# Cross-attention in four column groups, set-up in finer steps, and two text tiles weighted on ScalarE

## The diff under test

- Attention: scores of a group of four pairs of heads and of their leftover tile are all made first (`PT` holds five tiles), and `pv` is four rounds for a sequence. A round is eight float32 matmuls of 512 columns, each writing 32 output rows in a column group of its own; four go to the bank of outputs and four, with weights of ones, to a second bank, which receives the sum of each head already in the rows of that head. For the leftover tiles each matmul also reads a row group of 32. The copies of `attn_sum` and the matmuls of `attn_norm` are gone; VectorE inverts one bank and multiplies the other in. Both banks are held from the first round to the end.
- The values are placed once for all sequences instead of once for each.
- Set-up: splitting the keys and writing the ones become steps M that `ORDER` places; the load of `gpack` comes before the spreading of the keys, that of `vpack` after the experts' weights. The tables use fewer VectorE operations: rounding is fused, and the offset goes into the bias of the sine.
- Text layer, last two tiles of the last sequence: the four heads are scaled on ScalarE and summed by four matmuls with the identity, not by four VectorE operations and a transpose.
- `ORDER` is new throughout.

```diff
+def key_steps():
+
+    return [("k_split", 0, 0), ("ones", 0, 0)]
...
-    out += [("v_place", b, 0), ("x_bo", b, 0)]
+    out += ([("v_place", 0, 0)] if b == 0 else []) + [("x_bo", b, 0)]
     out += [("smax", b, t) for t in range(T)]
     out += [("smax_T", b, 0)]
-    for h in range(SC + 1):
-        if h < SC:
-            out.append(("score", b, h))
-        if h >= 1:
-            out.append(("pv", b, h - 1))
-        if h == NG + 1:
-            out.append(("attn_sum", b, 0))
-    out += [("attn_sum", b, 1), ("attn_norm", b, 0), ("o_proj", b, 0), ("ln_stats", b, "moe"), ("ln_apply", b, "moe"),
+    for g in range(2):
+        for n in range(NG):
+            out.append(("score", b, g * NG + n))
+            if g == 1 and n == 0:
+                out.append(("pv", b, 1))
+        out.append(("pv", b, 2 * g))
+    out += [("pv", b, 3), ("attn_sum", b, 0), ("attn_sum", b, 1), ("o_proj", b, 0), ("ln_stats", b, "moe"), ("ln_apply", b, "moe"),
...
+def summed(b, t):
+
+    return b == LAST and t >= HT_
...
-S H2 S H5 K H2 K W2 F2 W2 F W2 F W6 F H3 K H K2 H2 W K H2 K H18 K8 H W K H2 K H2 K3 H E10 H E6 H2 K E2 K H C2 K E6 K
...
+H S M S H K H3 K F H F H F3 M H4 K W K2 W K2 W6 K H K2 H K H2 K2 W H9 K H K H K H K4 W K H5 W4 K H E2 H E2 H2 K E5 H
...
-NPT = 2
+NPT = NG
+ROUNDS = 4
+
+
+def round_of(i):
+
+    return 2 * (i // NG) + (i % NG == NM)
...
-        if kind == "pv" and i % NG == 0:
-            held.add(take(("pv", b, 0, i // NG)))
+        if kind == "pv" and i == 0:
+            for g in range(2):
+                held.add(take(("pv", b, 0, g)))
...
-K_DVE = {"kgen_ang": ("y0", "x1", "x2", "x", "y1", "y2", "y"), "kgen_rot": ("e0", "e1", "e3", "e2"),
+K_DVE = {"kgen_ang": ("y0", "x1", "y1", "x", "y"), "kgen_rot": ("e0", "e1", "e2"),
...
-        VS = sb("VS", [P, 2, B, D])
-        VP = sb("VP", [P, 2, NG, GROWS])
+        VP = sb("VP", [P, B, 2, NM, 32])
+        VR = sb("VR", [P, B, 2, 32])
+        ZP = sb("ZP", [P, 2, 32])
+        ZL = sb("ZL", [P, 2, 32])
...
-            sp.dma_start(R2, r2pack.to_broadcast((P, R2N))).then_inc(r_in, 16)
+            sp.dma_start(R2[:, 0:R2_ALL], r2pack[:, 0:R2_ALL].to_broadcast((P, R2_ALL))).then_inc(r_in, 16)
+            sp.dma_start(R2[0:1, R2_ALL:R2N], r2pack[:, R2_ALL:R2N]).then_inc(r_in, 16)
+            sp.dma_start(G, gpack).then_inc(g_in, 16)
 
             for n, piece, rows in ((1, 0, (0, 1, 2)), (2, 1, (3, 4)), (3, 2, (5,))):
                 sp.wait_ge(k_pieces, n)
                 for p in rows:
                     sp.dma_start(KM[PROWS * p:PROWS * (p + 1)].rearrange("p j b k -> p j (b k)"),
                                  K3[:, piece].rearrange("p b k -> p (b k)")).then_inc(k_spread, 16)
-            sp.dma_start(V[:], vpack).then_inc(v_in, 16)
-            sp.dma_start(G, gpack).then_inc(v_in, 16)
...
+                    sp.dma_start(V[:], vpack).then_inc(v_in, 16)
...
-                    g, n = i // NG, i % NG
-                    dst = side[FILL[("pv", b, 0, g)][0]]
-                    if n == 0:
-                        free_for(pe, "pv", b, 0, g)
-                        pe.wait_ge(v_placed, b + 1)
-                    emptied(pe, "score", b, i)
-                    mm = pe.matmul(dst[0:GROWS, :], VP[:, g, n, :], PT[:, i % NPT, :], start=(n == 0), stop=(n == NG - 1))
-                    mm.then_inc(side_full[FILL[("pv", b, 0, g)][0]] if n == NG - 1 else pv_done, 1)
-                if kind == "attn_norm":
-
-                    dst, full = free_for(pe, kind, b, i)
-                    for g in range(2):
-                        pe.wait_ge(rz_ready, 2 * b + g + 1)
-                        mm = pe.matmul(dst[64 * g:64 * g + 64, :], cc("spread")[64:GROWS, :], ZR[g][64:GROWS, :],
-                                       start=True, stop=True)
-                    mm.then_inc(full, 1)
+                    g, rest = i // 2, i % 2
+                    if i == 0:
+                        for n in range(2):
+                            free_for(pe, "pv", b, 0, n)
+                        if b == 0:
+                            pe.wait_ge(v_placed, 1)
+                            emptied(pe, "setup_v", 0, 0, 4)
+                    for n in range(NM, NG) if rest else range(NM):
+                        emptied(pe, "score", b, NG * g + n)
+                    for n, vr in enumerate((ZL, VR)):
+                        dst = side[FILL[("pv", b, 0, n)][0]]
+                        for q in range(NM):
+                            c = slice(32 * q, 32 * q + 32)
+                            if rest:
+                                mm = pe.matmul(dst[c, :], vr[c, b, g, :] if n else vr[c, g, :], PT[c, NM, :], start=False, stop=(g == 1), tile_position=(32 * q, 32 * q))
+                            else:
+                                mm = pe.matmul(dst[c, :], VP[:, b, g, q, :] if n else ZP[:, g, :], PT[:, q, :], start=(g == 0), stop=False,
+                                               tile_position=(0, 32 * q))
+                        if i == ROUNDS - 1:
+                            mm.then_inc(side_full[FILL[("pv", b, 0, n)][0]], 1)
+                    if i < ROUNDS - 1:
+                        mm.then_inc(pv_done, 1)
                 if kind == "o_proj":
                     dst, full = free_for(pe, kind, b, i)
-                    pe.wait_ge(ot_ready, b + 1)
+                    emptied(pe, "pv", b, 0, 1)
...
+                    if summed(b, i):
+                        pe.wait_ge(top_scaled, b * T + i + 1 - plain_until(b * T + i))
+                        for h in range(H1):
+                            mm = pe.matmul(dst[0:NK, 0:P], TE[:, i % 2, h, :], ident, start=(h == 0), stop=(h == H1 - 1))
+                        mm.then_inc(full, 1)
+                    else:
+                        pe.wait_ge(top_acc, H1 * (plain_until(b * T + i) + 1))
+                        pe.transpose(dst[0:NK + 1, 0:P], AM[:, i % 2, :], ident).then_inc(full, 1)
...
-                if kind == "attn_sum":
-                    src, read = filled(act, "pv", b, 0, i)
-                    if b >= 1:
-                        emptied(act, "attn_norm", b - 1, 0)
-                    act.activation(ZR[i][64:GROWS, :], src[64:GROWS, :], ACT.Copy).then_inc(rz_ready, 1)
-                    act.activation(OV[64 * i:64 * i + 64, :], src[0:64, :], ACT.Copy).then_inc(read, 1)
...
+                if kind == "topw" and summed(b, i):
+                    n = b * T + i
+                    act.wait_ge(top_w, n + 1)
+                    for h in range(H1):
+                        ins = act.activation(TE[:, n % 2, h, :], TE[:, n % 2, h, :], ACT.Copy, scale=TZ[:, n % 2, 2, h:h + 1])
+                    ins.then_inc(top_scaled, 1)
...
-                if kind == "attn_norm":
-                    src, read = filled(dve, kind, b, i)
-                    emptied(dve, "pv", b, 0, 0)
-                    emptied(dve, "pv", b, 0, 1)
-                    dve.reciprocal(OT[:], src[:]).then_inc(read, 1)
-                    emptied(dve, kind, b, i)
-                    dve.tensor_tensor(OT[:], OT[:], OV[:], ALU.mult).then_inc(ot_ready, 1)
+                if kind == "attn_sum":
+                    src, read = filled(dve, "pv", b, 0, i)
+                    if i == 0:
+                        dve.reciprocal(OT[:], src[:]).then_inc(read, 1)
+                    else:
+                        emptied(dve, "pv", b, 0, 0)
+                        dve.tensor_tensor(OT[:], OT[:], src[:], ALU.mult).then_inc(read, 1)
...
-                    gelem(("x1", i), dve.tensor_scalar(G1b[:], G1a[:], cc("cosoff"), None, ALU.add))
-                    gelem(("x2", i), dve.tensor_scalar(G2a[:, :, 0:CA], G1b[:], ROUND, ROUND, ALU.add, ALU.subtract))
-                    gelem(("x", i), dve.tensor_tensor(G1b[:], G1b[:], G2a[:, :, 0:CA], ALU.subtract))
-                    gelem(("y1", i), dve.tensor_scalar(G1c[:], G1a[:], cc("sinoff"), None, ALU.add))
-                    gelem(("y2", i), dve.tensor_scalar(G2a[:, :, 0:CA], G1c[:], ROUND, ROUND, ALU.add, ALU.subtract))
-                    gelem(("y", i), dve.tensor_tensor(G1c[:], G1c[:], G2a[:, :, 0:CA], ALU.subtract))
+                    dve.tensor_scalar(G1b[:], G1a[:], cc("cosoff"), ROUND, ALU.add, ALU.add).then_inc(g_dve, 1)
+                    gelem(("y1", i), dve.tensor_scalar(G1c[:], G1a[:], cc("sinoff"), ROUND, ALU.add, ALU.add))
+                    dve.scalar_tensor_tensor(G1b[:], G1b[:], ROUND, G1a[:], ALU.subtract, ALU.subtract).then_inc(g_dve, 1)
+                    gelem(("y", i), dve.scalar_tensor_tensor(G1c[:], G1c[:], ROUND, G1a[:], ALU.subtract, ALU.subtract))
                 if kind == "kgen_rot":
                     G2b = G2b2[i % 2]
                     r1 = ga["r"][:, DH * i:DH * (i + 1)].unsqueeze(2).broadcast_to((P, DH, CC))
                     cv = cc("cvec").unsqueeze(1).broadcast_to((P, DH, CC))
-                    gelem(("e0", i), dve.tensor_tensor(G2b[:], r1, cv, ALU.mult))
```

(126 more changed lines are left out.)

78 lines of the change are left out of this document (34 added, 44 removed).

## The computation

```python
def xattn0(query, key):                 # 16 heads of 8, 77 keys
    q, k, v = heads(query @ Wq + bq), heads(key @ Wk + bk), heads(key @ Wv + bv)
    attn = softmax(einsum('bhqd,bhkd->bhqk', q, k) * SCALE)
    return merge(einsum('bhqk,bhkd->bhqd', attn, v)) @ Wo + bo
def moe(x):                             # 8 experts, hidden 512, top 2 of 8
    w = softmax(top2(x @ Wr + br))
    return sum(w[e] * (relu(x @ W1[e] + b1[e]) @ W2[e] + b2[e]) for e in range(8))
def text(x, ctx):                       # 4 heads of 32, the top 32 of 77 keys
    attn_mean = scatter(softmax(top_k(scores, 32))).mean(heads)
    c = attn_mean @ (ctx @ Wv)
    y = s4d(film(layernorm(x), c @ W_film_in))       # convolution, by a DFT
    xt = x + film(y, c @ W_film_out)
    return layernorm(xt + gelu_ffn(layernorm(xt)))
def quant(x): ...                       # int8 rows times an int8 128x128 matrix
x = x + xattn0(layernorm(x), ctx); x = x + moe(layernorm(x))
x = x + text(layernorm(x), ctx, masks); x = x + quant(layernorm(x))
```

## The kernel as it stood

| | before |
|---|---|
| median of 3 runs | 553.52 us (551.55 to 557.5) |
| the profiled execution's own time, and its span | 553.78 us, 552.0 us |
| TensorE matmul busy | 478.6 us (87%) |
| VectorE busy | 430.9 us (78%) |
| ScalarE busy | 264.7 us (48%) |
| GpSimd busy | 117.0 us (21%) |
| chain that ended last | TensorE 70%, VectorE 22%, ScalarE 3%, issue 3% |

### One profiled run, no edit

One profiled execution on the slowest core, in us unless ns is written; L12 is line 12 of the kernel. 1 busy time (PEld: TensorE's weight loads), 2 busy tenths in 40 slices (PEclk: granted clock), 3 DMA queues, 4 the chain that ended last, 5 costly groups with the idle time before them and its releaser, 6 DMA issues.

```text
span 552.0 us, 8986 instructions
## 1 busy us (share of the span) xinstructions
PE 478.6 (87%) x2883; PEld 370.6 (67%) x2883; DVE 430.9 (78%) x1781; ACT 264.7 (48%) x549; POOL 117.0 (21%) x198
## 2 busy tenths in 40 slices
PE   4386586799999999999999999999999999736971
PEld 3154234598975989848987985689878989514760
DVE  4378988885625787886797988899898789998667
ACT  4441466575456465564538456534474544411040
POOL 4522003122020031003015210310222331232021
PEclk9998595699999999999999999999999999956996
DMA  7900770002100004000003000000000000000000
GB/s 182 173 2 0 222 220 0 2 1 39 21 2 2 1 1 58 4 1 1 2 0 51 9 4 1 2 20 0 2 2 1 2 20 1 1 1 0 21 0 19
DMA packets 16176, 15.03 MB, mean 27 GB/s; under 512 B 1210, under 2 KB 14274, under 8 KB 16130
## 3 DMA queue, kind: packets, MB, share of 16 engines
q1 hardware_dynamic: 16130, 14.47, 11.7%
HBM read 9.15 MB, written 1.05 MB: 18 GB/s over the span
## 4 chain that ended last, share of the span: by engine, by line
PE 70%; DVE 22%; ACT 3%; issue 3%; POOL 2%; DMA 1%; DVEq 0%; POOLq 0%; ACTq 0%
PE moe_h L910 20%; PE moe_y L922 20%; PE side L865 5%; PE side L970 3%; PE side L980 2%; PE side L958 2%; DVE area L1394 2%; PE moe_h L932 2%; PE side L1001 2%; PE side L772 2%; DVE TOP L1384 1%; PE side L944 1%; PE side L989 1%; PE side L834 1%; PE side L1023 1%
## 5 line engine op out<-in xcount | busy, mean ns | idle before, releaser
L1132 ACT ACTIVATE HT<-moe_h,W 128x256 f32<-128x256 f32 x256 | 115.5, 473 | 104.0 <-PE moe_h L910 103.8
L910 PE MATMUL moe_h<-xnT_moe,W 128*128 128x256 f32 x512 | 138.0, 387 | 0.8 <-ACT HT L1132 0.7
L922 PEld LDWEIGHTS moe_y<-W,HT 128*128 128x128 f32 x1024 | 131.3, 192 | 8.8 <-issue 3.2
L922 PE MATMUL moe_y<-W,HT 128*128 128x128 f32 x1024 | 134.9, 276 | 0.0
L910 PEld LDWEIGHTS moe_h<-xnT_moe,W 128*128 128x128 f32 x512 | 88.3, 193 | 17.8 <-issue 7.2
L1370 DVE SCALAR_TENSOR_TENSOR X<-moe_y,RW,X 128x128 f32<-128x128 f32 x128 | 38.9, 346 | 8.1 <-PE moe_y L922 7.1
L865 PE MATMUL side<-PT,VP 128*72 128x512 f32 x80 | 43.1, 625 | 1.2 <-ACT PT L1112 1.2
L1394 DVE MATCH_REPLACE8 area<-TOP,area 128x77 f32<-128x77 f32 x192 | 40.9, 230 | 0.0
L932 PE MATMUL moe_h<-W 128*128 128x256 f32 x112 | 31.7, 436 | 0.0
L1384 DVE MAX8 TOP<-area 128x8 f32<-128x77 f32 x192 | 31.5, 230 | 0.0
L1704 POOL TENSOR_TENSOR area<-area 128x128 f32<-128x128 f32 x16 | 7.4, 463 | 110.3 <-ACT area L1155 110.3
(11 more groups left out here) (323 smaller groups left out, 851.8 us busy)
## 6 DMA issues: line engine op xcount, KB each, us to landing
W<-in_w SPq DMA_DIRECT2D x8, 512.0 KB, 7.7
QA<-Q SPq DMA_DIRECT2D x24, 128.0 KB, 4.4
X<-in_x SPq DMA_DIRECT2D x4, 256.0 KB, 6.5
KM<-area SPq DMA_DIRECT2D x6, 160.0 KB, 5.9
out_dram<-FO SPq DMA_DIRECT2D x3, 256.0 KB, 2.3
V<-in_vpack SPq DMA_DIRECT2D x1, 579.0 KB, 7.7
area<-in_r2pack SPq DMA_DIRECT2D x1, 576.0 KB, 8.0
area<-in_gpack SPq DMA_DIRECT2D x1, 576.0 KB, 8.5
```

Source lines behind the costliest of these rows:

```text
L910: pe.matmul(moe_h[n % 2][:, 0:HS], W1[:, e, c * P:(c + 1) * P], xnT_moe[:, b % 2, h * HS:(h + 1) * HS], start=True, stop=True).then_inc(mo ...
L922: mm = pe.matmul(moe_y[m % 2][:, t * P:(t + 1) * P], HT[:, m % 2, c, t * P:(t + 1) * P], W2[:, e, c, :], start=(c == 0), stop=(c == HC - 1))
L1132: act.activation(HT[:, m % 2, c, :], moe_h[n % 2][:, 0:HS], ACT.Relu, bias=wc("b1")[:, e * HC + c:e * HC + c + 1]).then_inc(moe_h_ready, 1)
```

## A guess before measuring

It took VectorE to set the pace before about 100 us and mostly after 450 us, TensorE between; gains of 6.5 (attention), 8 (set-up) and 1 (tail) sum to 15.5 us, giving 538 us, between 526 and 549.

## On the chip

Faster: a run takes 4.0% less time than it did.

| | before | after |
|---|---|---|
| median of 4 runs | 553.92 us (551.55 to 557.5) | 532.11 us (530.8 to 533.7) |
| ratio | | 0.9603, 95% interval 0.9563 to 0.9642 |
| profiled span | 552.0 us | 529.0 us |
| TensorE, VectorE, ScalarE busy | 478.6, 430.9, 264.7 us | 464.2, 422.4, 257.1 us |
| chain: TensorE, VectorE | 70%, 22% | 72%, 18% |

The kernel became 21.8 us faster. To see where, both spans are cut at the first and at the last expert matmul (before, its weight load starts at 102.7 us and the matmul itself right behind it). First the busy time in windows of before, then of after. Columns: window, its length, busy time and instructions of TensorE, of its weight loads, of VectorE, ScalarE and GpSimd, then the granted clock, the DMA share and GB/s.

A forecast was written before the change was run, and what follows sets the result against it.

The forecast's parts named there:

- Four narrow float32 matmuls in column groups cost one.: Attention, pv rounds: a set of four narrow matmuls in different column groups takes one's time, 0.87 to 0.9 us.
- What TensorE is spared under the experts (7.8 us) comes off the end almost one for one, 6.5 us.: Attention of three sequences under the experts: TensorE is spared about 2.6 us each, 7.8 us; 6.5 taken as gain.
- VectorE loses 6.2 us of operations in the set-up, and 2 us come from order and loads, 8 in all.: Set-up: four table parts spare VectorE 1.55 us each, 6.2 us; earlier gpack load and freer order give 2 us.
- The tail gives 1 us.: Tail: eight VectorE operations of 0.3 us go, 2.4 us; ScalarE detour and four matmuls per tile return part: 1 us.
- The way to end slower: two PSUM banks held through the rounds and the 3.4 us reciprocal, 562 us.: Attention: held pv banks leave two side banks; TensorE stalls 6 us a sequence, 562 us; slower by over 1%: 0.07.

## Afterwards

### Why the prediction was right in total, and where its steps were off

The prediction was 538 us, from 8 us in the set-up, 6.5 in the middle and 1 in the tail. Measured were 532.1 us against 553.9 (ratio 0.9603, 0.9563 to 0.9642); the profiled span fell by 23.0 us: 11.7 in the set-up, 6.5 in the middle, 4.8 in the tail.

**The main cause.** The gain needs the new steps and the new order of all steps together. With all the new steps merged in the old order (reciprocal and multiplication where the old reciprocal stood) the kernel took 554.6 us beside 556.3 of the kernel before, ratio 0.9985 (0.9963 to 1.0006): in that order the set-up became 7.9 us shorter (102.7 to 94.8), but the middle 4.8 us longer (365.3 to 370.1) and the tail 3.0 (84.0 to 87.0). With the new order up to the first expert step it took 549.5 us (0.9886), and with the new order throughout 532.1 us (0.9603). The span falls by 18.9 us in that last step: 12.6 in the middle, 3.7 in the tail, 2.6 in the set-up. So the set-up owes its gain mostly to the new steps, the middle and the tail owe theirs to the new order. The steps have a part in the middle too: before, TensorE was busy there for 364.5 of 365.3 us, so the same matmuls between the first and the last expert matmul could hardly have taken less in any order; the middle now takes 358.8. The old steps in an order of the new kind were not tried (it could have moved matmuls out of the middle), so what order alone is worth stays open. The old order also had to be translated to the new steps, so 554.6 us is the time of one fair translation, not the best.

**Step by step.**
- *Four narrow float32 matmuls in column groups cost one.* Right. A set of four takes 0.87 us. With half of the sets written to one column group, one matmul behind the other, and the outputs of the other groups left out, but the number and size of matmuls unchanged, the kernel took 571.5 us (one run), and such a set 3.43 us. The Trainium skill, in "TensorE: Matmul & The Clock Gate", section "Why this matters for your kernels", has column groups run at the same time; the trace agrees, with a factor of 3.9 for four groups.
- *What TensorE is spared under the experts (7.8 us) comes off the end almost one for one, 6.5 us.* The size was right (7.8 us less busy, 6.5 us shorter), the reason incomplete. In the old order the middle grew from 365.3 to 370.1 us with the same cheaper matmuls: TensorE's idle time went from 0.8 to 8.4 us, since engines walk fixed lists and a matmul of another layer stood 3.1 us behind the reciprocal on VectorE, rounds behind the exponential, and the clock granted in the first 25 us of the experts was 0.89 (0.93 before). With the new order it is idle for 2.1 us, and that clock is 1.00. That last difference is worth about 1.7 us, an estimate (0.07 of 25 us), and stood in no term of the forecast, so that 6.5 us came out to the tenth is in part luck. The step that failed is the silent one, that a full TensorE stays full when the steps are regrouped.
- *VectorE loses 6.2 us of operations in the set-up, and 2 us come from order and loads, 8 in all.* The direction held, the size was short by 3.7 us. Undoing the fused rounding of the tables alone put the kernel to 539.9 us and the set-up from 91.0 to 100.3 us, more than the operations' own 6.2. Yet VectorE is as busy ahead of the experts as before (76.26 against 75.67 us), for more of the tables is now made there: what fell is its idle time, from 27.0 to 14.7 us. The prediction counted VectorE's operations and took the stage as paced by them, though VectorE was idle for a quarter of it. The earlier load of gpack, the data of the tables, moved nothing by itself: it landed at 12.9 instead of 21.7 us with all new steps in the old order, and the first table operation on VectorE still started at 30.2 us, as before, since it waits for a ScalarE instruction that stands behind 4.40 us of key copies. In the new order that instruction comes first and the operation starts at 16.2 us, which needs the early load (landed at 10.5 us). The new order also keeps two GpSimd operations away from the layernorm ahead of the first expert, whose four VectorE operations then take 1.11 us instead of 3.70; how much of these 2.6 us reaches the end was not isolated.
- *The tail gives 1 us.* Too small by 3.8: it gave 4.8. VectorE's work behind the last expert fell by 5.8 us, from 65.18 to 59.40: two of four tiles are weighted on ScalarE there, and one was weighted before the last expert. With the weighting on ScalarE but the old order behind the set-up the tail was 87.0 us, and 82.9 with the new set-up, against 84.0 before, so the weighting by itself does not account for the gain. That the gain belongs to the order, which brings more of the text layer ahead of the last expert, fits these rows; it was not isolated.
- *The way to end slower: two PSUM banks held through the rounds and the 3.4 us reciprocal, 562 us.* A loss of this size is real, but what was shown is a wait in VectorE's list and not the banks. In the old order with the reciprocal where ScalarE's first copy of the sums had stood the kernel took 566.8 us, and with the attention alone changed 571.7. What the trace shows is VectorE waiting 13.9 us at the reciprocal in its list, ahead of the tables that the next matmuls need; moving the sum steps took 12 us off (554.6). Whether the held banks cost anything besides was not separated.

### What to carry to other kernels

When several in-order engines share one merged list, price a change twice: by what the critical engine is spared, and by what each engine will wait for at the new steps' places. A cheaper group of instructions left in its old place can lose what it saves (here the middle went from 365.3 to 370.1 us until the order was changed), and an instruction that waits for another engine should stand behind all work that does not need it. Where a stage is bound by one engine, look at its idle time as well as its operations, and undo one part at a time in the new order to learn what each is worth.

### What the runs showed of the hardware

The fused rounding needed no more time than the plain form: 1.23 us for 128x1024 float32 both as TENSOR_TENSOR and as SCALAR_TENSOR_TENSOR. But beside GpSimd it took more than twice that. Timeline of the changed kernel:

```profile
65.63 2.24 POOL L1809 TENSOR_TENSOR area<-area,C 128x1024 f32<-128x1024 f32 x1
66.14 2.81 DVE L1649 SCALAR_TENSOR_TENSOR area<-area 128x1024 f32<-128x1024 f32 x1
```

GpSimd's operation ends at 67.87 us and VectorE's at 68.95, 1.08 us later and so close to its whole undisturbed length. A stretching like this also lay on the way to the first expert in the kernel before: four VectorE operations of the layernorm (TENSOR_SCALAR, 128x128 float32) took 3.70 us beside two GpSimd operations, and 1.11 us in the changed kernel, where none runs beside them. The Trainium skill, in "SBUF — State Buffer", section "SBUF: two separate sides", has VectorE operations with two SBUF inputs and GpSimd operations that read SBUF share a port pair as an exclusive lock, the one that comes second waiting in full. The trace agrees to within 0.15 us: 2.81 us against 1.23 is 1.58 us of waiting, and GpSimd's operation ran for 1.73 us behind VectorE's start.
